# Maxima scores directly behind the scores, values last, and the output projection in one bank

### Which function is being tuned?

```python
q = split_heads(hidden_states @ Wq, q_len); k = ...; v = ...
q = q * cos + _rotate_half(q) * sin              # k likewise
scores = jnp.einsum('bhqd,bhkd->bhqk', q, k) * inv_sqrt_d + attention_mask
w = jax.nn.softmax(scores, axis=-1)
attn_output = jnp.einsum('bhqk,bhkd->bhqd', w, v)
a_k = split_heads(adapter @ Wk, adapter_len); a_v = ...
a_scores = jnp.tanh(gate) * jax.nn.softmax(q @ a_k * inv_sqrt_d)
attn_output = attn_output + jnp.einsum('bhqk,bhkd->bhqd', a_scores, a_v)
...
x = x + jnp.tanh(g_xattn[1]) * (attn_output @ Wo)
```

### What does the change do?

In each quad the maxima scores now stand directly behind the scores, and the values come last. The output projection fills one bank with 256 columns instead of two with 128, with one residual instead of two. The transpose of x moves from the end of quad 3 to quad 4, behind its scores. ScalarE and GpSimd follow: the adapter context is split ahead of the first weight chunk, and ScalarE's weight chunks move from quads 3 and 5 to quads 4 and 6.

```diff
-            FX, FQK, FV, FA, FQT0, FQT1, FKT0, FAT0, FKT1, FAT1, FO0, FO1, FM0, FM1 = range(14)
+            FX, FQK, FV, FA, FQT0, FQT1, FKT0, FAT0, FKT1, FAT1, FO, FM0, FM1 = range(13)
...
             def project_out_tensor(self, pe, b):
                 pe.wait_ge(self.ol, b + 1)
-                for half in range(2):
-                    bank = self.fill_ready(pe, self.FO0 + half, b)
-                    at = 3 * C + P * half
-                    for kc in range(KC):
-                        mm = split3(pe, bank[:, 0:P], ot_hi[:, kc, :], ot_lo[:, kc, :],
-                                    wa_hi[:, kc, at:at + P], wa_lo[:, kc, at:at + P], kc == 0, kc == KC - 1)
-                    mm.then_inc(self.mdone, 1)
+                bank = self.fill_ready(pe, self.FO, b)
+                for kc in range(KC):
+                    mm = split3(pe, bank[:, 0:C], ot_hi[:, kc, :], ot_lo[:, kc, :],
+                                wa_hi[:, kc, 3 * C:4 * C], wa_lo[:, kc, 3 * C:4 * C], kc == 0, kc == KC - 1)
+                mm.then_inc(self.mdone, 1)
...
                         self.sk_tensor(pe, b, par, g)
+                        if g == 4 and front:
+                            self.turn_x_tensor(pe, b + 2)
+                        if maxima:
+                            self.sq_tensor(pe, b + 1, 1 - par, g)
                         if g > 0:
                             self.pv_tensor(pe, b, par, g - 1)
                         elif out:
                             self.pv_tensor(pe, b - 1, 1 - par, QUADS - 1)
-                        if maxima:
-                            self.sq_tensor(pe, b + 1, 1 - par, g)
...
-                        if g == 3 and front:
-                            self.turn_x_tensor(pe, b + 2)
...
-                        if g in (3, 5):
-                            slot = int(g == 5)
-                            split_hi(act, slot, GROUPS // 2 + b + 1, self.next_weights(b, slot))
-                        if g == 3 and front:
+                        if g == 4 and front:
                             self.x_scalar(act, b + 2)
+                            self.adapter_scalar(act, b + 2)
+                        if g == 4:
+                            split_hi(act, 0, GROUPS // 2 + b + 1, self.next_weights(b, 0))
                         if g == 4 and front:
-                            self.adapter_scalar(act, b + 2)
                             self.project_v_scalar(act, b + 2)
...
+                        if g == 6:
+                            split_hi(act, 1, GROUPS // 2 + b + 1, self.next_weights(b, 1))
...
             def residual_vector(self, dve, b):
-                for half in range(2):
-                    bank = self.filled(dve, self.FO0 + half, b)
-                    xs = X[:, b, P * half:P * half + P]
-                    dve.scalar_tensor_tensor(xs, bank[:, 0:P], TG[:, 2:3], xs, ALU.mult, ALU.add
-                                             ).then_inc(self.read(self.FO0 + half, b), 1)
+                bank = self.filled(dve, self.FO, b)
+                dve.scalar_tensor_tensor(X[:, b, :], bank[:, 0:C], TG[:, 2:3], X[:, b, :], ALU.mult, ALU.add
+                                         ).then_inc(self.read(self.FO, b), 1)
...
                     for m in range(8):
+                        if m == 4 and front:
+                            self.x_vector(dve, b + 2)
...
-                        if m == 3 and front:
-                            self.x_vector(dve, b + 2)
...
+                    if front:
+                        self.adapter_gpsimd(pool, b + 2)
                     split(0)
                     if front:
-                        self.adapter_gpsimd(pool, b + 2)
                         self.rope_gpsimd(pool, b + 2)
```

More of the change, by code:

```diff
@@ L831, in fill_order @@
                     if b > 0:
-                        order += [(cls.FO0, b - 1), (cls.FO1, b - 1)]
+                        order += [(cls.FO, b - 1)]
                     if b + 2 < NSEQ:
@@ L838, in fill_order @@
                         order += [(f, b + 2) for f in front[4:]]
-                return order + [(cls.FO0, NSEQ - 1), (cls.FO1, NSEQ - 1)]
+                return order + [(cls.FO, NSEQ - 1)]
             def __init__(self):
@@ L1171, in adapter_scalar @@
                 if not isinstance(b, int) or b > 2:
-                    self.filled(act, self.FO1, b - 3)
+                    self.filled(act, self.FO, b - 3)
                 act.copy(ca_hi[:], CTXT[:, :, b, :]).then_inc(self.ch, 1)
```

### What did one profiled run look like?

One profiled execution on the slowest core, in us unless ns is written; L12 is line 12 of the kernel. 1 busy time (PEld: TensorE's weight loads), 2 busy tenths in 40 slices (PEclk: granted clock), 3 DMA queues, 4 the chain that ended last, 5 costly groups with the idle time before them and its releaser, 6 DMA issues.

```text
span 729.4 us, 13938 instructions
## 1 busy us (share of the span) xinstructions
PE 648.4 (89%) x5392; PEld 524.2 (72%) x5392; DVE 446.0 (61%) x1443; ACT 313.4 (43%) x607; POOL 187.3 (26%) x224
## 2 busy tenths in 40 slices
PE   2887599999999975799989898998967999999998
PEld 1333389999999954476767676676646888888887
DVE  7999945555555535568595876769534544545443
ACT  2121144444444422456456473655442443444442
POOL 7566520000000021223424232341121122222122
PEclk9998889999999986699999999999896999999999
DMA  5354110000000001111122111112200000000000
GB/s 187 99 154 134 36 55 1 1 1 1 1 2 1 1 14 23 33 36 47 38 55 59 44 43 38 47 40 58 49 24 1 9 1 8 8 9 7 8 9 8
DMA packets 20641, 25.36 MB, mean 35 GB/s; under 512 B 2528, under 2 KB 16224, under 8 KB 20320
## 3 DMA queue, kind: packets, MB, share of 16 engines
q1 hardware_dynamic: 20576, 24.47, 11.8%
HBM read 19.75 MB, written 1.05 MB: 29 GB/s over the span
## 4 chain that ended last, share of the span: by engine, by line
PE 64%; DVE 27%; ACT 3%; issue 2%; POOL 2%; DMA 1%; DVEq 0%; ACTq 0%
PE ps L83 17%; PE ps L85 15%; PE ps L84 15%; DVE ps L1348 4%; PE ps L651 4%; PE ps L1087 4%; DVE xn_then_rope L1371 3%; DVE row_max L1345 3%; DVE w_lo L227 3%; DVE mixed_t L377 3%; DVE z L369 3%; PE ps L1031 2%; PE ps L1068 2%; PE ps L1071 2%; PE ps L1048 2%
## 5 line engine op out<-in xcount | busy, mean ns | idle before, releaser
L83 PE MATMUL ps<-w_hi,xt_hi 128*128 128x352 f32 (+4 forms) x368 | 132.9, 361 | 3.0 <-DVE xt_lo L484 1.9
L84 PE MATMUL ps<-w_lo,xt_hi 128*128 128x352 f32 (+4 forms) x368 | 127.1, 345 | 0.0
L85 PE MATMUL ps<-w_hi,xt_lo 128*128 128x352 f32 (+4 forms) x368 | 126.9, 345 | 0.0
L610 ACT ACTIVATE silu_gate<-ps 128x176 f32<-128x176 f32 (+1 forms) x168 | 56.7, 339 | 140.1 <-PE ps L85 139.8
L1345 DVE TENSOR_REDUCE row_max<-ps 128x2 f32<-128x256 f32 x128 | 53.5, 418 | 57.0 <-PE ps L1048 57.0
L1269 ACT ACTIVATE probs<-ps 128x1024 f32<-128x1024 f32 x64 | 65.6, 1025 | 40.5 <-PE ps L1071 39.9
L83 PE MATMUL ps<-w_hi,hidden_t_hi 128*128 128x256 f32 (+1 forms) x272 | 81.9, 301 | 0.0
L83 PEld LDWEIGHTS ps<-w_hi,xt_hi 128*128 128x128 f32 x368 | 70.8, 192 | 10.7 <-DVE xt_lo L484 2.7
L84 PE MATMUL ps<-w_lo,hidden_t_hi 128*128 128x256 f32 (+1 forms) x272 | 76.2, 280 | 0.0
L85 PE MATMUL ps<-w_hi,hidden_t_lo 128*128 128x256 f32 (+1 forms) x272 | 76.2, 280 | 0.0
L85 PEld LDWEIGHTS ps<-w_hi,xt_lo 128*128 128x128 f32 x368 | 71.0, 193 | 6.0
(11 more groups left out here) (170 smaller groups left out, 1353.9 us busy)
## 6 DMA issues: line engine op xcount, KB each, us to landing
w_raw<-in_w_ffn SPq DMA_DIRECT2D x32, 404.0 KB, 3.3
q_blocks<-q_t SPq DMA_DIRECT2D x64, 48.0 KB
toeplitz<-in_toep SPq DMA_DIRECT2D x16, 128.0 KB, 2.1
residual<-in_x SPq DMA_DIRECT2D x2, 512.0 KB, 4.5
ctx_t<-in_ctx_t SPq DMA_DIRECT2D x1, 1024.0 KB, 6.8
wa_raw<-in_w_attn SPq DMA_DIRECT2D x1, 1024.0 KB, 4.7
out<-residual SPq DMA_DIRECT2D x8, 128.0 KB, 1.7
mask_q<-in_mask_q SPq DMA_DIRECT2D x8, 64.0 KB, 2.3
```

What stands on the lines that cost most here:

```text
L83: pe.matmul(out, hi, w_hi, start=first, stop=False)
L84: pe.matmul(out, hi, w_lo, start=False, stop=False)
L85: return pe.matmul(out, lo, w_hi, start=False, stop=last)
L610: act.activation(self.silu_of(u), self.parts(u)[0], ACT.Silu).then_inc(self.silu, 1)
```

### How fast was the old version?

| | before |
|---|---|
| median of the runs, us | 732.52 |
| profiled execution, us | 731.2 |
| its span, us | 729.4 |
| granted TensorE clock, mean | 0.946 |
| TensorE matmul busy, us | 648.4 (89%) |
| VectorE busy, us | 446.0 (61%) |
| ScalarE busy, us | 313.4 (43%) |
| GpSimd busy, us | 187.3 (26%) |
| chain that ended last | PE 64%, DVE 27%, ACT 3%, issue 2%, POOL 2%, DMA 1% |

### What was expected?

The attention chain handing over between TensorE and VectorE was taken as the bound. Terms of 1.0, 1.1 and 1.5 less 0.7 us gave 2.9 a full step, 14.5 for five, plus 1 to 2, cut to 14: 718.5 us, range 712 to 727.

### What happened to the run time?

The kernel now needs 3.1% less time.

The kernel after took 709.55 us (median of 4 runs, 707.64 to 711.51), the kernel before, measured again on the same chip, 732.45 us (732.32 to 732.59). The ratio is 0.9687, with a 95% interval of 0.9651 to 0.9724. Two of the four runs took 707.6 and 707.7 us, two took 711.4 and 711.5; the profile is of one of the longer two.

What follows compares the result with a forecast made beforehand.

Steps and rivals of the forecast that it cites:

- the gain of a full step: Attention stage, each of five full steps of about 31.3 us: three terms less an overlap give about 2.9 us.
- the overlap: Third quad's values stand on TensorE between maxima scores and projection once VectorE is ahead: about 0.7 us off the gain.
- Maxima scores ahead of the values: Last quad's values: maxima scores no longer stand behind them, so VectorE starts its half about 1.0 us earlier.
- GpSimd's weight split moved behind VectorE's scaling of the maxima: Maxima's scaling on VectorE, 1.26 us against 0.18 elsewhere: a later GpSimd split should free about 1.1 us.
- One bank: Output projection in one bank: queries and keys skip the residual wait, following at about 413.8 instead of 415.4, 1.5 us.
- no term for TensorE's clock: Full step of the kernel before taken as about 31.3 us, five of the eight; no clock effect stated.
- the small terms at the ends: First step and the two last of the attention stage: 1 to 2 us more gain.
- the deduction: Other halves, GpSimd's sums and ScalarE's copies among them, become nearly limiting at once: a few us off, giving 14 us.
- The route to slower: Late split ahead of GpSimd's rope sum, TensorE blocked on maxima scores: 1 us lost in six steps, 738 us; slower 0.04.
- what held up the scaling: Maxima's scaling on VectorE, 1.26 us: held up by GpSimd's weight split of 1.92 us, as both end together.

### Why was the prediction too cautious?

**The cause of the outcome.** The gain is shorter waits where the work passes between TensorE and VectorE, a shorter output projection, and a TensorE clock that no longer falls. The five full steps (1 to 5 of the eight, 0 to 7) became 2.83 us shorter each (31.35 to 28.52), 14.2 us in all: TensorE's waits for VectorE fell from 2.5 to 0.46 us a step, and the projection, six matmuls instead of twelve, takes some 0.56 us less. The 0.2 us that are left of the 2.83 weren't traced. On top of it, with TensorE waiting less its clock no longer falls to half, which is worth 6.2 us: steps 1, 4 and 6 had lost 1.55, 1.55 and 3.1 us. Step 6 gains another 1.9 us, the last step and the normalization behind it 1.3 us, and the first 0.1 us. That makes 23.7 us, and 23.6 us were measured in the attention.

**Holds: the gain of a full step.** The prediction summed three terms less an overlap to 2.9 us; measured are 2.83 us. That it came so close is partly luck: the terms were 0.5 us too large together, and the overlap was too large by as much. The terms, each tested alone on the kernel before:

- Maxima scores ahead of the values, forecast 1.0 us: alone the new order took 1.01 us off a full step.
- GpSimd's weight split moved behind VectorE's scaling of the maxima, forecast 1.1 us. The scaling itself fell from 1.26 to 0.18 us, but alone the move took only 0.77 us off a step. The maxima scores of quad 4 still stood behind the values on TensorE, and VectorE now waited 0.21 us for them, so it couldn't use all of it.
- One bank, forecast 1.5 us because queries and keys no longer wait for the residual: alone it took 1.28 us off a step. They stood 1.43 us closer behind the start of the projection; some 0.56 us of that is the projection itself, whose matmuls follow every 0.11 to 0.12 us with 128 columns and with 256, so that half as many take about half as long.
- The overlap, forecast 0.7 us: the three alone add up to 3.06 us, together they gave 2.83, an overlap of 0.23 us. With the values put ahead of the maxima scores again in the kernel after, a step lost 0.49 us, not 1.01: beside the other two parts the new order is worth half of what it is worth alone. That the rest is given back where the values now stand between maxima scores and output projection, as the prediction argued, fits this but was not measured by itself.

**Failed: no term for TensorE's clock.** This is the main miss. The prediction took a full step of the kernel before as 31.3 us. Two of the five took 32.9 us, with the same matmuls and a granted clock of 0.81 in quad 4 (1.00 in the others); and in step 6 the clock was 0.68 there, with a wait of 1.54 us for VectorE ahead of the fall. When TensorE's waits in the kernel before were filled with matmuls that do nothing useful, no step ran at half clock there any more, and the seven steps from 0 to 6 took 6.3 us less. So shorter waits paid twice. The Trainium skill says under "TensorE: Matmul & The Clock Gate", Part 1, that the array runs at half rate by default and that activity releases it; this case agrees: with one of the three waits left idle, matmuls of 512 columns followed at 0.43 us behind it in step 2, and at 0.23 us at the same place with that wait filled too.

**Failed: the small terms at the ends.** The prediction gave the first step and the last two "1 to 2 us more". Without the clock they brought 3.3 us: 0.1, 1.9 and 1.3 us. Step 6 has the same held-up scaling as the full steps, 1.54 us there: with GpSimd's split moved alone step 6 took 23.62 us, 1.4 us less than the 25.00 with only its wait filled. The last step ends with an output projection whose matmuls start 0.21 us apart, twice the 0.11 of the full steps, and six of twelve went: with one bank alone this stretch took 29.83 us instead of 30.92.

**Failed: the deduction.** The prediction took "a few" off because GpSimd's sums and ScalarE's copies would become limiting at once. No loss of that size showed: a full step came out at 28.52 us, against 28.4 from the sum. The route to slower, a late weight split in the way of the sum of the rotated queries and keys on GpSimd, did not come about either: in step 3 of the kernel after that sum started right behind the split, at 411.61 us, while the chain that ended last stayed on TensorE until 414.49 us.

**Holds: what held up the scaling.** The prediction read it from two rows that end together, VectorE's scaling and GpSimd's split. With the weight splits moved and nothing else, all 16 scalings took 0.18 us. The Trainium skill says under "SBUF — State Buffer", Who interferes with whom, that VectorE's `tensor_scalar` can enter a mode that needs the port pair shared with GpSimd, and that whoever comes second waits for the whole instruction. The trace agrees: the split began first, and the scaling ended with it each time (410.54 + 1.92 and 411.25 + 1.25 us in step 3 of the kernel before).

### What carries over to other kernels?

Where a chain changes engine, put the work that the other engine waits for ahead of the work that only has to be done, and count bank turns as dependencies: one fill fewer took a residual off the path of a projection that has nothing to do with it. Look also at how many matmuls a result is cut into: here one of 256 columns took as long as one of 128. Compare steps that do the same work in the trace: two of five that were 1.55 us longer were a clock term in plain sight, and where the clock falls behind a wait of TensorE, as it did here, that wait costs more than its length. A VectorE instruction seven times its usual length that ends together with a GpSimd instruction is worth moving: that alone took 0.77 us off each step here.

### What was not expected of the hardware?

Which of the like steps lost the clock changed between kernels: steps 1 and 4 in the kernel before, steps 2 and 5 with two of three waits filled, and none in steps 1 to 5 with any one part of the change alone, though waits of 0.6 to 0.7 us stayed in quad 4 there, and one of 1.18 us ahead of them in two of the three kernels. In the kernel with two waits filled a single wait of 0.71 us stood directly ahead of the fall. What picks the step is open; that filling all three waits ended it was seen in one profile of that kernel.
